# Combine weights of a mixture of experts: spread over partitions by DMA from DRAM in place of a TensorE product

### What is the reference?

```python
def _L1_ffn_ref(hidden_states, gate_w, w_gate, w_up, w_down, sw_gate, sw_up, sw_down):
    ...
    logits = jnp.einsum('th,eh->te', x, gate_w)
    scores = jax.nn.softmax(logits, axis=-1)
    topk_w, topk_idx = jax.lax.top_k(scores, K)
    topk_w = topk_w / jnp.sum(topk_w, axis=-1, keepdims=True)
    combine = jnp.zeros((T, E), dtype=x.dtype)
    combine = combine.at[jnp.arange(T)[:, None], topk_idx].add(topk_w)
    g = jnp.einsum('th,ehi->tei', x, w_gate)
    u = jnp.einsum('th,ehi->tei', x, w_up)
    a = jax.nn.silu(g) * u
    a = a * combine[:, :, None]
    y = jnp.einsum('tei,eih->th', a, w_down)
    sg = x @ sw_gate
    su = x @ sw_up
    y = y + jax.nn.silu(sg) * su @ sw_down
    return y.reshape(orig_shape)
```

### What was edited?

The combine weights of 17 rows (16 experts and a row of ones for the shared expert) are stored to a scratch in DRAM after the routing. For every unit two DMAs read rows of it back and repeat them over the partitions that belong to their expert, into one of 10 slots of SBUF. GpSimd multiplies SiLU's output by the slot; VectorE then multiplies by the value bank. The matmul into the weight bank, its two operands and the split of the combine weights into head and rest are gone. The load of the next block's weights is issued after the unit's rows, in unit 9 of the issuing loop, which runs up to 10 units ahead.

```diff
-        raw, raw_rows = s.sb("raw", [P, WIDTH]), s.sb("raw_rows", [2 * ROWS, BH])
+        raw = s.sb("raw", [P, WIDTH])
...
-        pick = s.sb("pick", [P, 2, BH], F32R)
-        parts = s.sb("combine_parts", [P, NB * T], F32R)
...
+        shares, spread = s.sb("shares", [EXPERTS + 1, NB * T]), s.sb("spread", [P, SLOTS, GT])
+        shares_out = nc.dram_tensor("combine_rows", (EXPERTS + 1, NB * T), F32).ap()
...
+        def halves(block, t):
+
+            first = block * BH + t * P
+            edges = [f for f in range(first + 16, first + P, 16) if owner(f) != owner(f - 16)] or [first + P // 2]
+            return (0, edges[0] - first, owner(first)), (edges[0] - first, P, owner(first + P - 1))
...
+            @block.sync
+            def _(sp):
+                for g in range(NG):
+                    sp.wait_ge(split, g + 1)
+                    sp.dma_start(shares_out[:, g * GT:(g + 1) * GT],
+                                 shares[:, g * GT:(g + 1) * GT]).then_inc(shares_stored, 16)
...
-                set_rows(act, 0, 0)
...
-                    nc.scalar.activation(parts[0:ROWS, g * GT:(g + 1) * GT], c_bank[g][:, :], ACT.Copy).then_inc(split, 1)
+                    nc.scalar.activation(shares[:, g * GT:(g + 1) * GT], c_bank[g][0:EXPERTS + 1, :],
+                                         ACT.Copy).then_inc(split, 1)
...
-                for g in range(NG):
-                    dve.wait_ge(split, g + 1)
-                    nc.vector.tensor_tensor(parts[ROWS:2 * ROWS, g * GT:(g + 1) * GT], c_bank[g][:, :],
-                                            parts[0:ROWS, g * GT:(g + 1) * GT].bitcast(F32), ALU.subtract)
...
                 load(sp, 1)
-                with sp.Fori(2, BLOCKS) as b:
-                    load(sp, b)
+                sp.wait_ge(shares_stored, 16 * NG)
+                for n in range(LAST):
+                    b, g, t, k = n // UNITS, n % UNITS // TILES, n % TILES, n % SLOTS
+                    wait(sp, scaled_made, n - SLOTS + 1)
+                    for p0, p1, e in halves(b, t):
+                        sp.dma_start(spread[p0:p1, k, :], shares_out[e, g * GT:(g + 1) * GT].partition_broadcast(p1 - p0)
+                                     ).then_inc(spread_in[k], 16)
+                    if n % UNITS == SLOTS - 1 and 0 < b < BLOCKS - 1:
+                        load(sp, b + 1)
...
-                                                     (value_bank, VALUE, scaled_made, value_made)):
+                                                     (value_bank, VALUE, hidden_made, value_made)):
...
-                        wait(pe, hidden_made, n - 1)
-                        nc.tensor.matmul(weight_bank[r][:, :], pick[:, w, t * P:(t + 1) * P],
-                                         parts[:, g * GT:(g + 1) * GT], start=True, stop=True).then_inc(weight_made, 1)
...
+                def scale(b, u, n, r):
+                    k = u % SLOTS
+                    pool.wait_ge(silu_made, n + 1)
+                    pool.wait_ge(spread_in[k], 32 * (b * (UNITS // SLOTS) + u // SLOTS + 1))
+                    wait(pool, hidden_made, n - 1)
+                    nc.gpsimd.tensor_tensor(scaled[:, r, :], silu[:, r, :], spread[:, k, :],
+                                            ALU.mult).then_inc(scaled_made, 1)
...
                         n, r = b * UNITS + u, u % 2
+                        scale(b, u, n, r)
                         if begun(b, u, 1):
                             rest(n - 1, 1 - r)
...
-                        dve.wait_ge(silu_made, n + 1)
+                        dve.wait_ge(scaled_made, n + 1)
                         dve.wait_ge(value_made, n + 1)
-                        wait(dve, hidden_made, n - 1)
-                        nc.vector.tensor_tensor(scaled[:, r, :], silu[:, r, :], value_bank[r][:, :],
-                                                ALU.mult).then_inc(scaled_made, 1)
-                        dve.wait_ge(scaled_made, n + 1)
-                        dve.wait_ge(weight_made, n + 1)
                         wait(dve, hl_made, n - 1)
-                        nc.vector.tensor_tensor(hidden[:, r, :], scaled[:, r, :], weight_bank[r][:, :],
+                        nc.vector.tensor_tensor(hidden[:, r, :], scaled[:, r, :], value_bank[r][:, :],
                                                 ALU.mult).then_inc(hidden_made, 1)
```

### What did one profiled run look like?

One profiled execution on the slowest core, in us unless ns is written; L12 is line 12 of the kernel. 1 busy time (PEld: TensorE's weight loads), 2 busy tenths in 40 slices (PEclk: granted clock), 3 DMA queues, 4 the chain that ended last, 5 costly groups with the idle time before them and its releaser, 6 DMA issues. The chain is left out here.

```text
span 1677.7 us, 21057 instructions
## 1 busy us (share of the span) xinstructions
PE 1348.8 (80%) x6627; PEld 1034.2 (62%) x6628; DVE 974.3 (58%) x1447; ACT 729.8 (44%) x1592; POOL 740.8 (44%) x702
## 2 busy tenths in 40 slices
PE   3899999999999403404878999783589999999997
PEld 3788888988988302103423333462368888888886
DVE  5344444444444496787689999789453333333333
ACT  3344444444444334787666666361333333323321
POOL 2232332332321262262379888688344343434332
PEclk8999999999999756757989999996689999999999
DMA  6310120120000002000010000000110101010001
GB/s 187 90 51 11 41 51 11 40 50 0 0 0 0 1 0 91 0 0 0 14 51 0 1 0 1 1 1 1 52 51 1 52 1 52 1 51 0 0 0 50
DMA packets 36294, 42.14 MB, mean 25 GB/s; under 512 B 4880, under 2 KB 32448, under 8 KB 35968
## 3 DMA queue, kind: packets, MB, share of 16 engines
q1 hardware_dynamic: 36224, 41.30, 8.6%
HBM read 39.19 MB, written 2.10 MB: 25 GB/s over the span
## 5 line engine op out<-in xcount | busy, mean ns | idle before, releaser
L2155 POOL TENSOR_TENSOR moe_hidden_rest<-moe_hidden,moe_hidden_head 128x512 fp32r<-128x512 f32 x100 | 129.0, 1290 | 266.3 <-ACT moe_hidden_head L2126 266.3
L375 POOL TENSOR_TENSOR attn_probs<-attn_probs,attn_inverse_sums 128x512 f32<-128x512 f32 x64 | 66.6, 1040 | 352.1 <-DVE attn_inverse_sums L529 352.1
L2194 DVE TENSOR_TENSOR moe_scaled<-moe_silu,moe_value_bank 128x512 f32<-128x512 f32 x100 | 68.8, 688 | 260.9 <-PE moe_value_bank L2081 260.9
L2133 ACT ACTIVATE moe_silu<-moe_gate_bank 128x512 f32<-128x512 f32 x100 | 59.8, 598 | 297.6 <-PE moe_gate_bank L2081 297.6
L1554 POOL TENSOR_TENSOR s_u<-s_dx,s_b_rows 128x1024 f32<-128x1024 f32 x64 | 149.6, 2356 | 6.2 <-ACT s_b_rows L1511 6.2
L1594 DVE TENSOR_TENSOR_SCAN s_h<-s_decay,s_u 128x1024 f32<-128x1024 f32 x64 | 146.1, 2283 | 3.9 <-POOL s_u L1554 3.8
L1465 PE MATMUL s_y_bank<-s_hc,all_ident 128*128 128x512 f32 x256 | 127.9, 623 | 0.5 <-DVE s_hc L1603 0.5
L573 ACT ACTIVATE attn_probs<-attn_s_bank,attn_neg_max 128x128 f32<-128x128 f32 x256 | 90.4, 365 | 66.9 <-DVE attn_neg_max L522 66.9
L546 ACT ACTIVATE attn_probs_turned<-attn_t_bank 128x512 f32<-128x512 f32 x64 | 38.2, 597 | 165.8 <-PE attn_t_bank L413 165.8
L515 DVE TENSOR_SCALAR attn_keys<-attn_k_bank,attn_bk 128x512 f32<-128x512 f32 x64 | 48.1, 751 | 72.2 <-PE attn_k_bank L394 72.2
L522 DVE TENSOR_REDUCE attn_neg_max<-attn_s_bank 128x4 f32<-128x512 f32 x64 | 44.3, 692 | 65.8 <-PE attn_s_bank L459 64.1
(11 more groups left out here) (322 smaller groups left out, 3894.1 us busy)
## 6 DMA issues: line engine op xcount, KB each, us to landing
moe_raw<-in_moe_gate SPq DMA_DIRECT2D x5, 640.0 KB, 4.1
moe_raw<-in_moe_value SPq DMA_DIRECT2D x5, 640.0 KB, 5.2
moe_raw<-in_moe_down SPq DMA_DIRECT2D x5, 640.0 KB, 7.4
all_x<-in_x SPq DMA_DIRECT2D x4, 512.0 KB, 5.6
all_y<-in_ctx SPq DMA_DIRECT2D x1, 2048.0 KB, 13.3
attn_codes<-in_L_attn_wq_codes SPq DMA_DIRECT2D x8, 256.0 KB, 2.6
attn_scales<-in_L_attn_wq_scales SPq DMA_DIRECT2D x32, 64.0 KB, 3.3
attn_codes<-in_L_attn_wk_codes SPq DMA_DIRECT2D x8, 256.0 KB, 3.8
```

The costliest lines, as they stand in the source:

```text
L375: nc.gpsimd.tensor_tensor(PR[:, j, :, :], PR[:, j, :, :], RS[:, j, :].unsqueeze(2).to_broadcast([P, GB, T]), ALU.mult).then_inc(probs_made, 1)
L2155: nc.gpsimd.tensor_tensor(HL[:, r, :], hidden[:, r, :], HH[:, r, :].bitcast(F32), ALU.subtract).then_inc(hl_made, 1)
L2194: nc.vector.tensor_tensor(scaled[:, r, :], silu[:, r, :], value_bank[r][:, :], ALU.mult).then_inc(scaled_made, 1)
```

### How long did it take before?

| what | value |
|---|---|
| time, median of 3 runs | 1677.77 us (1677.14 to 1681.47) |
| profiled execution: its own time, its span | 1679.52 us, 1677.7 us |
| busy over the span: PE, DVE, ACT, POOL | 80%, 58%, 44%, 44% |
| mean granted TensorE clock, share of full speed | 0.911 |
| the unit loop of the experts | from about 1227 to 1660 us of the span |
| DMA over the whole span | 42.14 MB, 25 GB/s |
| loads of a block's weights, 640 KB each, issue to landing | 4.1, 5.2 and 7.4 us (median of 5) |

### What was expected?

TensorE was taken to set the pace in the expert loop of about 430 us. From 1677.8 us, minus 22.6 (matmul), minus 0.7 (ScalarE copying), plus 3.5 (wait at the start) gave 1658 us, 8 times in 10 between 1650 and 1669.

### Did it help?

Run time went down by 0.69%.

The changed kernel takes 1666.91 us (median of 4 runs, 1665.65 to 1668.60) beside 1677.81 us for the kernel before on the same chip: a ratio of 0.9931, 95% interval 0.9914 to 0.9949, 10.9 us less. Its profiled execution took 1665.65 us, with a span of 1663.9 us; busy shares are PE 80%, DVE 54%, ACT 44% and POOL 52%, the mean granted clock is 0.905.

A forecast was written before the change was run, and what follows sets the result against it.

The forecast's parts named there:

- the start: Expert loop's start: first rows land near 1236.5 us behind three weight loads; TensorE waits about 3 to 4 us, plus 3.5.
- the routing: At the stage's start, ScalarE copying of 0.72 us ahead of the exponential goes, minus 0.7 us.
- The matmul's price: Expert loop: one of 19 matmuls goes per unit, 0.226 us in each of 100 units, minus 22.6 us.
- GpSimd's product: Each expert-loop unit: GpSimd gains a 128x512 product, sized like its 1.29 us subtraction.
- the feared way to a slower kernel: Expert loop: GpSimd's operations stretch 40% beside DMA writes, 4.6 us in 64 units; near 1700 us; chance of slower 0.08.
- the turn just fits: Expert-loop unit: GpSimd's 3.3 us of work fits 4.07 us, hidden tile's rest ready some 2 us before its down product.

### Why was the prediction right in its direction and too large in its gain?

**Main cause of the outcome.** The expert loop is paced by TensorE, 0.226 us a matmul, and one of a unit's 19 matmuls goes. That is worth 22.6 us over 100 units, and it came: with only that matmul left out of the kernel before (98 of its 100), the time fell by 21.7 us. Of this the changed kernel kept 10.9 us (the loop 11.4 us). The rest went at the start, 6.0 us of waiting and 1.1 us more at half clock, and at the four borders between blocks, 4.0 us net. With the first combine-weight rows loaded ahead of the next block's weights and the weight pieces made one unit earlier, the loop came out 23.0 us shorter than before (1655.44 beside 1681.11 us for the whole kernel).

**The forecast as a whole** was 1658 us, from minus 22.6 us for the matmul, minus 0.7 us in the routing and plus 3.5 us at the loop's start, with a range from 1650 to 1669 us. The 1666.91 us lie inside the range because it was wide, not because the sum was right: the sum was 8.9 us too low. Three terms make 7.6 us of that: the borders, set at nothing (4.0), the start (2.5 too small) and the clock, set at nothing (1.1).

**The matmul's price** was right: 18 matmuls to a unit at an unchanged 0.226 us.

**GpSimd's product** was right as a size: 1.29 us foreseen, 1.292 measured, and no stretching beside the DMA; the feared way to a slower kernel did not come. The step that failed is "the turn just fits", by which GpSimd's three operations of a unit (the new product, the subtraction for the rest of the hidden tile, a weight piece), 3.3 us, go into a unit of 4.07 us at no cost. They do fit inside a block, where TensorE waits for nothing. But the fit was reckoned for the hidden tile alone, which has about 2 us to spare. The last weight piece, which GpSimd does behind the other two in the block's last unit, has no unit to spare: the next block opens on it. It ends 1.2 us after TensorE's last matmul ends, and TensorE waits 1.4 us at each of four borders. With the pieces one unit earlier these waits were zero, and the loop was 6.7 us shorter. This term, 4.0 us net of the gaps that the kernel before has there, was missing from the sum.

**The start** was foreseen as a wait for the first rows, and too small: 3.5 us set, 6.0 us waited. The forecast had the rows issued directly behind the three weight loads, 1.2 us after the loop's first matmul, and landing 9.2 us after it. What failed is the issue: SyncE first waits 2.8 us for the stores of the combine weights to land, a term that the forecast put at nothing. The rows were issued 4.0 us after the first matmul and landed 10.9 us after it, although from issue to landing they took 6.9 us and not the 8.0 us foreseen. And TensorE, at full clock in its first units, ran out of work 7.1 us after its start, not 8.7. The queue behind the weight loads and the stores' slow landing were shown by taking them away: with the rows ahead of the weight loads the wait fell from 6.0 to 2.7 us, and with stores of 32 rows, too, to none for that matmul. That TensorE ran out earlier is read from the trace alone. From issue to landing the rows took 6.9 us behind 1.9 MB of weights and 3.8 us ahead of them. This agrees with the Trainium skill, DMA: Bandwidth & Descriptors, section "Queues, rings and completion order", by which each DMA engine takes a ring's descriptors in order.

**The clock** was left out: after 5.95 us without work TensorE made 13 matmuls at half clock (granted clock 0.50), 2.7 us, of which 1.1 us is more than the kernel before pays in its first unit. The changed kernel pays nothing in its first unit; why is not shown.

**The routing** came out 0.9 us shorter (24.54 us from its first TensorE work to the loop, 25.41 before), against 0.7 foreseen. With the loop's 11.4 us that is 12.3 us in the profiled executions; the medians of the whole kernel differ by 10.9 us, with a 95% interval from 8.6 to 14.4 us.

### What carries over to other kernels?

When an operation moves to an engine with room, don't ask only whether its turn fits into the cycle; ask what is last in that turn, and who opens on it at the next border. A prefetch at a stage's start belongs in the queue in the order in which the stage needs it: what TensorE needs in its third unit goes ahead of weights that nobody touches before the fifth unit. And a trip through DRAM is priced with both landings, the store's and the load's, since the load's issue waits for the store: here 2.8 us of waiting for the one and 6.9 us to the other.

### What did the runs show of the hardware that was not expected?

While stores of 17 rows to DRAM were under way the mean DMA share was 0.06 at 23 GB/s, as of one busy engine of 16, and the load that waits for four of them, 34 KB each, went out 4.6 us after the last issue. With stores of 32 rows, 64 KB each, the share was 0.36 at 86 GB/s, and it went out after 1.3 us. The Trainium skill, DMA: Bandwidth & Descriptors, section "Why a DMA increments its semaphore by 16 and not by 1", says that a copy is spread over the largest number of engines up to 16 that divides the slowest dimension of both its source and its destination; for 17 rows that is one, for 32 it is 16. The trace agrees for 17 rows with the share of 0.06, and for 32 rows shows that it is more than one.

TensorE's granted clock fell to 0.50 after a wait of 5.95 us and stayed at 1.00 after one of 2.7 us at the same place, with the first rows ahead of the weight loads.
